# Values laid out in the row order of the states' outputs in a two-block attention and recurrence kernel

## The chip, the cores and the metric

One core of a Trainium2 chip runs the kernel. The metric is the device time of one execution in microseconds. Three executions of the kernel before took 612.57, 614.8 and 619.41 us; the median is 614.8 us.

## The reference, cut to what matters

A first block (cross attention over 64 context rows and 64 own rows, then a small MLP) is followed by a second block with a recurrence. The part that the change touches is the recurrence and the normalisation behind it, for 32 sequences of 64 steps and 256 channels, which are 32 heads of 8:

```python
w = jnp.exp(-jnp.exp(w)).reshape(B, L, H, S)
r, k, v = ...                                  # projections, (B, L, H=32, S=8)
def step(s, inp):
    k_l, v_l, w_l, r_l = inp
    a = k_l[..., :, None] * v_l[..., None, :]
    out = jnp.einsum('bhs,bhst->bht', r_l, faaaa * a + s)
    return a + w_l[..., None] * s, out
y = scan(step, s0, ...)
gm = jnp.mean(y, axis=-1, keepdims=True)       # per head, over its 8 channels
gv = jnp.mean((y - gm) ** 2, axis=-1, keepdims=True)
y = ((y - gm) * jax.lax.rsqrt(gv + EPS)) * gn_w + gn_b
```

The output of a step is the state's part (r against the state) plus a bonus: the sum over a head's keys of r times u times k, times the value v. The mean over a head is taken away from the whole.

## The kernel before, in words

The 32 sequences go in 8 groups of 4 (256 tokens). Three stages are in flight at once: in one pass of `both`, group g0 is in the attention block, group g1 in the first part of the recurrence block, group g2 in the rest. Each engine has its own queue, written out by hand in its own `both`; semaphores tie them, and PSUM banks are shared by a fixed list of uses per bank (`BANK_USES`): a use may fill a bank when the use ahead of it has been freed.

Channels lie on partitions in this part: 128 partitions are 16 heads of 8 channels, and two such halves stand beside each other along the 512 columns (half, sequence, step). A value v of channel t of head n of a half lies on partition 8n + t.

For group g1 the steps are these. TensorE projects v (`proj("v", ...)`, L357); ScalarE copies it to `v_sb` (`keep("v", ...)`, L907). SyncE's queue then issues eight DMAs from SBUF to SBUF (`spread_v`, L310): DMA t reads the 16 partitions of `v_sb` that hold channel t of the 16 heads and writes each of them eight times, so that all 128 partitions of `kv[:, t]` hold the value of channel t of their own head. GpSimd waits for the first four (`first_states(0)`, L1093, a small copy), multiplies the first three by the keys (`keys_by_values`, L1100), does a step for group g2 in between (`xr_low`, L1110, which waits for ScalarE's `part_hi`), multiplies the fourth, then reads the states (`read_state`, L1121), with the second small copy `first_states(1)`, which waits for the other four spreads, behind the first of the reads. VectorE scans the states (`scan`, L1315) and multiplies the last four spreads by the keys itself (L1311). TensorE sums the products over a head's keys (`y_sum`, L599) in two parts; that puts the outputs into another row order in PSUM: the row of channel t and head n is 32·(t mod 4) + 16·(t div 4) + n.

Behind that: ScalarE copies this sum to SBUF (`keep("y", ...)`, L907), TensorE turns the rows back into channel order and takes the mean away in the same product (`y_centred`, L608, matrix `to_heads`), VectorE adds the centred bonus (`y_out`, L1321), ScalarE squares (`y_square`, L916), TensorE averages the squares (`variance`, L618). The centred bonus comes from a product of its own: `bonus_sum` (L591) sums r·u·k over a head, `v_centred` (L586) takes each head's mean from v, ScalarE copies that to `v_c` (L907), VectorE multiplies the two (`bonus_out`, L1299).

On TensorE's queue, in the pass of a middle group, `bonus_sum` and `v_centred` stand ahead of `turn_norm` (L385), `ffn_value` (L376), the first part of `y_sum`, the four `mlp_up` (L507) and the second part of `y_sum`; then come `mlp_down` (L518) in pieces with `y_centred` and `variance` between them.

Of the kernel before, what the change touches and what calls it, by code (L numbers as in the profile page):

```python
# [10 lines left out]
NH1, S = 32, 8  # L11
# [3 lines left out]
P = 128  # L15
# [20 lines left out]
    ["xa", "mix1", "v", "mix4", "g"],  # L36
    ["maa", "mix3", "k", "decay1", "vc", "y"],
    ["rstd", "+mix0", "+r", "+decay2", "+bonus", "+yc", "+var"],
# [9 lines left out]
def build(nc, io):  # L48
# [5 lines left out]
    with ExitStack() as ctx:  # L54
        def sb(name, shape, dt=f32):
            return ctx.enter_context(nc.sbuf_tensor(name, shape, dt))
# [4 lines left out]
        def sem(name):  # L61
            return ctx.enter_context(nc.semaphore(name))
# [21 lines left out]
        ident = sb("ident", [P, P])  # L84
        block = sb("block", [P, P])
        centre = sb("centre", [P, P])
        mean16 = sb("mean16", [P, P // S])
# [69 lines left out]
        k1, r1 = sb("k1", [P, H, GB, L]), sb("r1", [P, H, GB, L])  # L157

        v_sb = sb("v_sb", [P, H * T])

        part_hi, part_lo = sb("part_hi", [P, H, T], f32r), sb("part_lo", [P, H, T], f32r)
        gate = sb("gate", [P, H, T])
        ew = gate[:, :, :].rearrange("p h (b l) -> p h b l", l=L)
        v_c = sb("v_c", [P, H * T])
        ruk, bonus = sb("ruk", [P, H, T]), sb("bonus", [P, H * T])
# [44 lines left out]
        def room(eng, use, g):  # L210

            before = uses_before(use, g)
            if not (isinstance(before, int) and before == 0):
                eng.wait_ge(bank_free[BANK_OF[use][0]], before)

        def taken(eng, use, g):

            eng.wait_ge(bank_free[BANK_OF[use][0]], uses_before(use, g) + 1)

        def filled(ins, use):  # L220
            ins.then_inc(bank_full[BANK_OF[use][0]], 1)
# [25 lines left out]
        s0_done, state_done, rs_done = sem("s0_done"), sem("state_done"), sem("rs_done")  # L247
        sq_done, newton_done, gwide_done = sem("sq_done"), sem("newton_done"), sem("gwide_done")
        z2_done, z_done = sem("z2_done"), sem("z_done")
# [9 lines left out]
        def seqs(ap):  # L259
# [13 lines left out]
                    (decay_w2, "decay_w2"), (wr, "wr"), (wk, "wk"), (wv, "wv"), (wg_in, "wg"), (wo, "wo"),  # L273
                    (fwk, "fwk"), (fwr_in, "fwr"), (fwv, "fwv"), (block, "block"), (mean16, "mean16"),
                    (head_sum, "head_sum"), (to_heads, "to_heads"),
                    (centre, "centre"), (s0, "s0"), (edge, "edge")]

        @blk.sync
        def _(sp):
# [22 lines left out]

            def spread_v(g):

                taken(sp, "v", g)
                for t in range(S):
                    if t in SPREAD_BEHIND:
                        full(sp, SPREAD_BEHIND[t], g)
                    sp.dma_start(kv[:, t, :, :].rearrange("p a l -> p (a l)")[:, 1:H * T],  # L310
                                 v_sb[t::S, 0:H * T - 1].unsqueeze(1).broadcast_to([P // S, S, H * T - 1])
                                 ).then_inc(spread_in[t], 16)
# [36 lines left out]
        def _(pe):  # L349
# [232 lines left out]

            def v_centred(g):
                taken(pe, "v", g)
                room(pe, "vc", g)
                filled(mm(psum("vc")[:, :], centre[:, :], v_sb[:, :], start=True, stop=True), "vc")  # L586

            def bonus_sum(g):
                pe.wait_ge(ruk_done, g + 1)
                room(pe, "bonus", g)  # L590
                filled(mm(psum("bonus")[:, :], block[:, :], ruk[:, :, :], start=True, stop=True), "bonus")  # L591

# [11 lines left out]

            def y_centred(g):
                taken(pe, "y", g)
                room(pe, "yc", g)
                filled(mm(psum("yc")[:, :], to_heads[:, :], y_rows[:, :, :].rearrange("p h t -> p (h t)"),  # L608
                          start=True, stop=True), "yc")

            def variance(g):
                pe.wait_ge(sq_done, g + 1)
                room(pe, "var", g)
                n = P // S
                for t in range(TT):
                    for h in range(H):
                        c = (t * H + h) * n
                        last = mm(psum("var")[:, c:c + n], sq[:, h, t * P:(t + 1) * P], mean16[:, :],  # L618
                                  start=True, stop=True)
                filled(last, "var")  # L620
# [47 lines left out]
            def both(g0, g1, g2):  # L668
# [69 lines left out]
                if b:  # L738
                    if not a: hold(8, 1)
                    bonus_sum(g1)  # L740
                    v_centred(g1)
                if a:
# [51 lines left out]
        def _(act):  # L794
# [109 lines left out]

            def keep(use, dst, g):
                full(act, use, g)
                freed(fn(dst, psum(use)[:, :], ACT.Copy), use)  # L907
# [5 lines left out]

            def y_square(g):
                taken(act, "yc", g)
                fn(sq[:, :, :], yc[:, :, :], ACT.Square).then_inc(sq_done, 1)  # L916

# [40 lines left out]
            def both(g0, g1, g2, par):  # L958
# [46 lines left out]
                if a:  # L1005
                    rms_norm(g0)
                if b:
                    keep("vc", v_c[:, :], g1)
                if a:
# [8 lines left out]
                if b:  # L1018
                    keep("y", y_rows[:, :, :], g1)
                    mg_high(g1)  # L1020
                if a:
                    exp_table()
                if b:
                    y_square(g1)
                    gate_tanh(g1)
# [158 lines left out]
        def _(dve):  # L1184
# [111 lines left out]
            def bonus_out(g):  # L1296
                taken(dve, "vc", g)
                full(dve, "bonus", g)
                freed(tt(bonus[:, :], psum("bonus")[:, :], v_c[:, :], mult), "bonus")  # L1299

# [17 lines left out]
            def y_out(g):  # L1318
                full(dve, "yc", g)
                taken(dve, "bonus", g)  # L1320
                freed(tt(yc[:, :, :].rearrange("p h t -> p (h t)"), psum("yc")[:, :], bonus[:, :], add), "yc")  # L1321

# [182 lines left out]
def shape_constants():  # L1505

    p = np.arange(P)
    same = (p[:, None] // S == p[None, :] // S).astype(np.float32)

    t, n = p // 32 + 4 * (p % 32 // 16), p % 16  # L1510
    to_heads = ((n[:, None] == p[None, :] // S) * ((t[:, None] == p[None, :] % S) - 1 / S)).astype(np.float32)
    sel = np.broadcast_to((p[:, None] % 32 == np.arange(TILES)[None, :])[:, :, None], (P, TILES, P))
    return {
        "ident": np.eye(P, dtype=np.float32),
        "sel": np.ascontiguousarray(sel.astype(np.float32)),
        "block": same,
        "centre": np.eye(P, dtype=np.float32) - same / S,
        "mean16": np.ascontiguousarray((p[:, None] // S == np.arange(P // S)[None, :]).astype(np.float32) / S),
        "head_sum": np.stack([(p[:, None] // S == np.arange(32)[None, :] - 16 * i).astype(np.float32)
                              for i in range(2)], axis=1),  # L1520
        "to_heads": to_heads,
        "parity": np.stack([(p // DH % 2 == i).astype(np.float32) / DH for i in range(2)], axis=1),
    }
# [54 lines left out]
```

## Time and profile before

| | us |
|---|---|
| median of three executions | 614.8 |
| the profiled execution | 615.42 |
| its span, first to last instruction | 613.6 |
| TensorE busy | 544.2 |
| VectorE busy | 404.2 |
| GpSimd busy | 307.8 |
| ScalarE busy | 270.1 |

The profiled execution took 615.42 us, of which 613.6 us lie between its first and its last instruction. The mean granted TensorE clock is 0.954 of full speed. The busy times are sums over stages that have different limits, and TensorE's includes matmuls that only keep it running in the first and the last passes (L666). A pass of a middle group takes about 66 us. What ends a wait is read stage by stage, from the chain of work that ended last and from the order of each engine's instructions in time.

### The profile page before, as it was taken

To read this page: it belongs to the slowest core of one execution; us is meant where nothing else is said; L and a number is where in the kernel's file an instruction comes from. 1 tells how busy PE (TensorE), PEld (TensorE's weight loads), DVE (VectorE), ACT (ScalarE), POOL (GpSimd) and SP (SyncE) were. 2 spreads that over 40 slices of the span, in tenths; PEclk is the share of its full clock that TensorE was granted. 3 is DMA by queue.
4 is the path that set the end of the run, shared out by engine and by line. 5 is a ranking of instruction groups with operands and counts; after the bars stand their busy time and mean duration, and the time that the engine had idled before them with its cause. 6 is when DMAs were issued, how large, how long until landed. Compare 5 with 4: busy or idle time off the path is not lost.

```text
span 613.6 us, 14230 instructions
## 1 busy us (share of the span) xinstructions
PE 544.2 (89%) x5784; PEld 453.9 (74%) x5784; DVE 404.2 (66%) x683; ACT 270.1 (44%) x528; POOL 307.8 (50%) x276
## 2 busy tenths in 40 slices
PE   6888799888999799979998999979997969997786
PEld 6788678677877687768876787768776847876575
DVE  3413528865796659774987479675977497558742
ACT  3247244544653455545563464345553535331012
POOL 3010167615793279507871479327950697039600
PEclk8999879998999799999999799979998998999889
DMA  8801025001502060014102050206000510041000
GB/s 287 303 11 53 2 48 126 26 1 28 113 2 77 0 137 0 17 60 100 37 0 77 21 116 0 78 2 139 1 21 16 113 26 1 19 98 41 1 18 18
DMA packets 21035, 34.24 MB, mean 56 GB/s; under 512 B 2816, under 2 KB 17408, under 8 KB 20864
## 3 DMA queue, kind: packets, MB, share of 16 engines
q1 hardware_dynamic: 20336, 33.21, 21.0%
q8 instruction: 31, 0.51, 0.4%
q10 hardware_dynamic: 656, 0.43, 0.2%
q14 instruction: 12, 0.10, 0.1%
HBM read 14.79 MB, written 2.10 MB: 28 GB/s over the span
## 4 chain that ended last, share of the span: by engine, by line
PE 40%; POOL 19%; DVE 16%; issue 11%; DMA 6%; ACT 5%; SPq 2%; POOLq 1%; ACTq 0%; DVEq 0%
POOL kv L1121 10%; PE quad L518 9%; POOL kv L1100 5%; DMA kv<-v_sb 5%; DVE kv L1315 4%; PE bank L357 4%; PE bank L376 3%; PE bank L549 3%; DVE nmax L1206 3%; PE quad L462 2%; PE quad L465 2%; DVE kv L1311 2%; PE quad L507 2%; PE bank L599 2%; POOL kv L1093 2%
## 5 line engine op out<-in xcount | busy, mean ns | idle before, releaser
L1315 DVE TENSOR_TENSOR_SCAN kv<-w_sh,kv 128x512 f32<-128x512 f32 x64 | 119.6, 1888 | 4.5 <-POOL kv L1100 3.3
L1121 POOL TENSOR_TENSOR kv<-r,kv 128x512 f32<-128x512 f32 x64 | 104.4, 1646 | 22.8 <-DVE kv L1315 22.8
L1106 POOL TENSOR_TENSOR kv<-kv,xa 128x512 f32<-128x512 f32 x32 | 37.0, 1180 | 88.5 <-DVE kv L1280 88.5
L518 PE MATMUL quad<-w,prob_T 128*128 128x256 f32 x256 | 60.2, 384 | 0.0
L518 PEld LDWEIGHTS quad<-w,prob_T 128*128 128x128 f32 x256 | 47.5, 190 | 14.7 <-issue 9.2
L821 ACT ACTIVATE prob_T<-quad,mask_col 128x1024 f32<-128x1024 f32 x32 | 33.9, 1110 | 42.2 <-PE quad L465 42.2
L1083 POOL TENSOR_TENSOR vare<-mv,eps 128x2 f32<-128x2 f32 x16 | 3.2, 202 | 84.5 <-DVE mv L1254 84.5
L1100 POOL TENSOR_TENSOR kv<-k,kv 128x504 f32<-128x504 f32 x32 | 44.7, 1418 | 0.0
L1280 DVE SCALAR_TENSOR_TENSOR kv<-bank,cols,sx 128x256 f32<-128x256 f32 x64 | 25.8, 478 | 23.0 <-PE bank L549 23.0
L1206 DVE TENSOR_REDUCE nmax<-quad 128x8 f32<-128x1024 f32 x32 | 37.7, 1219 | 4.3 <-PE quad L442 4.3
L1264 DVE TENSOR_TENSOR xr<-xc 128x512 f32<-128x512 f32 x8 | 5.5, 692 | 49.2 <-ACT xc L850 49.2
L872 ACT ACTIVATE prob_T<-quad,b 128x256 f32<-128x256 f32 x64 | 26.8, 470 | 22.8 <-PE quad L507 22.8
L1311 DVE TENSOR_TENSOR kv<-k,kv 128x504 f32<-128x504 f32 x32 | 34.9, 1091 | 0.8 <-POOL kv L1093 0.6
L477 PEld LDWEIGHTS quad<-v_one,prob_T 128*64 128x64 f32 x1024 | 31.5, 138 | 3.1 <-issue 2.3
L666 PEld LDWEIGHTS quad<-ones 128*128 128x128 bf16 x492 | 29.9, 101 | 4.1 <-issue 3.2
L477 PE MATMUL quad<-v_one,prob_T 128*64 128x18 f32 x1024 | 32.2, 211 | 0.6 <-ACT prob_T L821 0.6
L462 PE MATMUL quad<-nmax_T,sel 32*128 32x128 f32 x512 | 31.1, 315 | 1.3 <-ACT prob_T L821 1.1
L666 PE MATMUL quad<-ones 128*128 128x128 bf16 x492 | 31.6, 225 | 0.0
L1078 POOL TENSOR_TENSOR h_lo<-h_T,h_hi 128x1024 fp32r<-128x1024 f32 x8 | 18.9, 2358 | 22.8 <-ACT h_hi L944 22.8
L462 PEld LDWEIGHTS quad<-nmax_T,sel 32*128 32x128 f32 x512 | 26.3, 225 | 4.8 <-issue 3.7
L465 PE MATMUL quad<-q_T,k_T 32*128 32x128 f32 x512 | 29.6, 302 | 0.0
L843 ACT ACTIVATE xh<-x,offset,rstd_ln 128x256 f32<-128x256 f32 x32 | 17.4, 593 | 20.9 <-POOL offset L1088 20.9
(199 smaller groups left out, 1337.5 us busy)
## 6 DMA issues: line engine op xcount, KB each, us to landing
kv<-v_sb SPq DMA_DIRECT2D x64, 255.5 KB, 4.9
h_T<-in_h_T SPq DMA_DIRECT2D x8, 512.0 KB, 5.0
x_tok<-in_x SPq DMA_DIRECT2D x8, 256.0 KB, 4.2
out<-o SPq DMA_DIRECT2D x8, 256.0 KB, 2.2
mask_i<-in_mask SPq DMA_DIRECT2D x8, 128.0 KB, 4.2
w<-in_w SPq DMA_DIRECT2D x1, 1024.0 KB, 11.0
sel<-in_sel SPq DMA_DIRECT2D x1, 512.0 KB, 7.9
rows<-in_rows ACTq DMA_DIRECT2D x1, 384.0 KB, 5.2
```

What stands on the lines that cost most here:

```text
L462: mm(quad[:, r, j * P:(j + 1) * P], sel[32 * r:32 * r + 32, 4 * bp + j, :], nmax_T[32 * r:32 * r + 32, :], start=j == 0, stop=False, skip_ ...
L465: last = mm(quad[:, r, j * P:(j + 1) * P], k_T[32 * r:32 * r + 32, h, b, :], q_T[32 * r:32 * r + 32, h, b, :, :], start=False, stop=True, ...
L477: last = mm(psum(f"o{bp}")[L * i:L * i + L, n * SLOT:(n + 1) * SLOT], prob_T[:, 2 * bp + i, r, h * P + par * L:h * P + (par + 1) * L], v_o ...
L518: last = mm(psum(f"mlp{t}")[:, 0:C], hid[:, k, t * P:(t + 1) * P], w2[:, k, :], start=k == 0, stop=k == FC - 1)
L666: mm(bank[b][:, 0:P], ones[:, :], ones[:, :], start=True, stop=True)
L821: fn(prob_T[:, b, :, :], quad[:, :, c:c + H * P], ACT.Exp, bias=mask_col[:, bass.ds(g * GB + b, 1)]).then_inc(exp_done, 1)
L1100: tt(kv[:, t, :, 1:L], k1[:, :, :, 0:L - 1].rearrange("p h b l -> p (h b) l"), kv[:, t, :, 1:L], mult).then_inc(early_kv, 1)
L1106: tt(m, m, xa[:, :, :, 1:L + 1].rearrange("p h b l -> p (h b) l"), add).then_inc(mixed_done, 1)
L1121: tt(states, r1[:, :, :, :].rearrange("p h b l -> p (h b) l"), states, mult).then_inc(rs_done, 1)
L1206: nc.vector.tensor_reduce(nmax[:, r:r + 2, 4 * bp:4 * bp + 4], quad[:, r:r + 2, :].rearrange("p r (j k) -> p r j k", j=4), AX.X, amax, neg ...
L1311: tt(kv[:, t, :, 1:L], k1[:, :, :, 0:L - 1].rearrange("p h b l -> p (h b) l"), kv[:, t, :, 1:L], mult).then_inc(late_kv, 1)
L1315: nc.vector.tensor_tensor_scan(states, w_sh[:, :, :, :].rearrange("p h b l -> p (h b l)"), states, 0.0, mult, add).then_inc(state_done, 1)
```

## The change

Values are projected into the row order of the states' outputs: the columns of the weight `wv` are permuted on the host, so that v of channel t and head n comes out on partition 32·(t mod 4) + 16·(t div 4) + n. Each spread then reads 16 neighbouring partitions in place of 16 partitions that lie eight apart. The bonus is summed straight into this row order (`block_rows` in place of `block`) and multiplied with `v_sb` itself; `v_centred`, its matrix `centre`, its bank use and ScalarE's copy of it go. VectorE adds the bonus to the outputs' rows in place of ScalarE's copy, ahead of the product that turns and centres, and ScalarE copies and squares what that product gives. The next group's copy to `v_sb` waits until the bonus of the group before has been multiplied.

```diff
-    ["maa", "mix3", "k", "decay1", "vc", "y"],
+    ["maa", "mix3", "k", "decay1", "y"],
...
+            def v_row(t):
+                return 32 * (t % 4) + 16 * (t // 4)
...
                     sp.dma_start(kv[:, t, :, :].rearrange("p a l -> p (a l)")[:, 1:H * T],
-                                 v_sb[t::S, 0:H * T - 1].unsqueeze(1).broadcast_to([P // S, S, H * T - 1])
+                                 v_sb[v_row(t):v_row(t) + P // S, 0:H * T - 1].unsqueeze(1).broadcast_to([P // S, S, H * T - 1])
...
-            def v_centred(g):
-                taken(pe, "v", g)
-                room(pe, "vc", g)
-                filled(mm(psum("vc")[:, :], centre[:, :], v_sb[:, :], start=True, stop=True), "vc")
...
-                filled(mm(psum("bonus")[:, :], block[:, :], ruk[:, :, :], start=True, stop=True), "bonus")
+                filled(mm(psum("bonus")[:, :], block_rows[:, :], ruk[:, :, :], start=True, stop=True), "bonus")
...
             def variance(g):
-                pe.wait_ge(sq_done, g + 1)
+                taken(pe, "yc", g)
...
             def keep(use, dst, g):
+                if use == "v" and not first(g):
+                    taken(act, "bonus", g - 1)
...
-            def y_square(g):
-                taken(act, "yc", g)
-                fn(sq[:, :, :], yc[:, :, :], ACT.Square).then_inc(sq_done, 1)
+            def y_keep(g):
+                full(act, "yc", g)
+                fn(yc[:, :, :], psum("yc")[:, :], ACT.Copy)
+                freed(fn(sq[:, :, :], psum("yc")[:, :], ACT.Square), "yc")
...
-                if b:
-                    keep("vc", v_c[:, :], g1)
...
-                    keep("y", y_rows[:, :, :], g1)
                     mg_high(g1)
...
-                    y_square(g1)
+                    y_keep(g1)
...
             def bonus_out(g):
-                taken(dve, "vc", g)
                 full(dve, "bonus", g)
-                freed(tt(bonus[:, :], psum("bonus")[:, :], v_c[:, :], mult), "bonus")
+                freed(tt(bonus[:, :], psum("bonus")[:, :], v_sb[:, :], mult), "bonus")
...
             def y_out(g):
-                full(dve, "yc", g)
+                full(dve, "y", g)
                 taken(dve, "bonus", g)
-                freed(tt(yc[:, :, :].rearrange("p h t -> p (h t)"), psum("yc")[:, :], bonus[:, :], add), "yc")
+                freed(tt(y_rows[:, :, :].rearrange("p h t -> p (h t)"), psum("y")[:, :], bonus[:, :], add), "y")
...
+    q = np.arange(P)
+    v_rows = np.concatenate([h * P + q % 16 * S + q // 32 + 4 * (q % 32 // 16) for h in range(H)])
...
-        "wv": rows_of(l1["Wv"].T)
+        "wv": rows_of(l1["Wv"].T[:, v_rows])
```

## Rows read from the trace of the kernel before

**Rows 1.** Busy time, share of the span and instructions of each engine (page).

```profile
PE 544.2 (89%) x5784; PEld 453.9 (74%) x5784; DVE 404.2 (66%) x683; ACT 270.1 (44%) x528; POOL 307.8 (50%) x276
```

**Rows 2.** The chain that ended last, shares of the span by engine (page).

```profile
PE 40%; POOL 19%; DVE 16%; issue 11%; DMA 6%; ACT 5%; SPq 2%; POOLq 1%; ACTq 0%; DVEq 0%
```

**Rows 3.** That chain in time, one middle pass: start us, length us, what.

```profile
352.02 5.41 DMA kv<-v_sb
...
361.71 1.38 issue
...
387.39 1.92 PE quad L518 x8
```

**Rows 4.** Stretches: length, busy us (instructions) by engine, PE clock, DMA share, GB/s.

```profile
12.00:16.00 4.00, 4.00 (x19) 3.62 (x19) 0.63 (x2) 1.76 (x4) 3.04 (x2) 0.65 1.01 407
...
352.00:360.00 8.00, 8.00 (x134) 6.98 (x133) 3.41 (x7) 6.04 (x13) 6.06 (x6) 1.00 0.99 210
...
546.00:554.00 8.00, 7.78 (x72) 6.41 (x71) 3.16 (x7) 6.12 (x14) 1.27 (x3) 1.00 0.99 211
```

**Rows 5.** DMA issues of the spreads: count, KB each, us to landing (page).

```profile
kv<-v_sb SPq DMA_DIRECT2D x64, 255.5 KB, 4.9
```

**Rows 6.** GpSimd in time, same middle pass: start, length, instruction, idle before it.

```profile
357.68 0.55 POOL L1093 COPY kv<-s 128x32 f32 x1 [1.89 <-DMA kv<-v_sb]
358.16 3.55 POOL L1100 TENSOR_TENSOR kv<-k,kv 128x504 f32<-128x504 f32 x3
363.12 2.29 POOL L1110 TENSOR_TENSOR part_lo<-xr,part_hi 128x512 fp32r<-128x512 f32 x1 [1.41 <-ACT part_hi L927]
365.38 2.00 POOL L1100 TENSOR_TENSOR kv<-k,kv 128x504 f32<-128x504 f32 x1
367.34 2.20 POOL L1121 TENSOR_TENSOR kv<-r,kv 128x512 f32<-128x512 f32 x1
369.48 1.18 POOL L1093 COPY kv<-s 128x32 f32 x1
```

**Rows 7.** GpSimd in time, first and last group.

```profile
94.91 0.24 POOL L1093 COPY kv<-s 128x32 f32<-128x32 f32 x1 [2.72 <-DMA kv<-v_sb]
...
100.95 2.06 POOL L1121 TENSOR_TENSOR kv<-r,kv 128x512 f32<-128x512 f32 x1 [1.23 <-DVE kv L1315]
...
552.73 0.24 POOL L1093 COPY kv<-s 128x32 f32<-128x32 f32 x1 [7.23 <-DMA kv<-v_sb]
...
556.95 2.18 POOL L1110 TENSOR_TENSOR part_lo<-xr,part_hi 128x512 fp32r<-128x512 f32 x1
```

**Rows 8.** TensorE in time, same middle pass as rows 6.

```profile
373.49 1.02 PE L591 MATMUL bank<-ruk,block 128*128 128x512 f32 x2
374.35 1.02 PE L586 MATMUL bank<-v_sb,centre 128*128 128x512 f32 x2
375.25 0.65 PE L385 MATMUL quad<-ident,prob_T 128*128 128x128 f32 x4
...
386.32 1.07 PE L599 MATMUL bank<-kv,head_sum 128*32 128x512 f32 x8 [0.35 <-POOL kv L1121]
```

**Rows 9.** ScalarE and VectorE in time, behind the second part of `y_sum`.

```profile
387.45 0.60 ACT L907 ACTIVATE yc<-bank 128x512 f32<-128x512 f32 x1 [0.61 <-PE bank L599]
...
390.21 0.69 DVE L1321 TENSOR_TENSOR yc<-bank,bonus 128x512 f32<-128x512 f32 x1 [3.35 <-PE bank L608]
...
390.93 0.63 ACT L916 ACTIVATE ruk<-yc 128x512 f32<-128x512 f32 x1 [0.65 <-DVE yc L1321]
```

**Rows 10.** Stretches around two idle times of TensorE, columns as in rows 4.

```profile
500.90:506.20 5.30, 0.02 (x1) 0.00 (x0) 5.17 (x5) 1.60 (x6) 5.22 (x5) 1.00 0.00 0
...
506.40:509.70 3.30, 3.30 (x10) 2.82 (x11) 2.54 (x4) 2.44 (x4) 3.30 (x3) 0.50 0.00 0
...
556.40:559.20 2.80, 0.04 (x2) 0.02 (x1) 2.80 (x2) 0.00 (x0) 2.80 (x3) 1.00 0.00 0
559.20:562.00 2.80, 2.80 (x22) 2.37 (x23) 1.88 (x2) 0.60 (x1) 2.80 (x2) 1.00 0.00 0
```

More of the change, by code:

```diff
@@ L84, in build @@
         ident = sb("ident", [P, P])
-        block = sb("block", [P, P])
-        centre = sb("centre", [P, P])
+        block_rows = sb("block_rows", [P, P])
         mean16 = sb("mean16", [P, P // S])
@@ L163, in build @@
         ew = gate[:, :, :].rearrange("p h (b l) -> p h b l", l=L)
-        v_c = sb("v_c", [P, H * T])
         ruk, bonus = sb("ruk", [P, H, T]), sb("bonus", [P, H * T])
@@ L247, in build @@
         s0_done, state_done, rs_done = sem("s0_done"), sem("state_done"), sem("rs_done")
-        sq_done, newton_done, gwide_done = sem("sq_done"), sem("newton_done"), sem("gwide_done")
+        newton_done, gwide_done = sem("newton_done"), sem("gwide_done")
         z2_done, z_done = sem("z2_done"), sem("z_done")
@@ L273, in build @@
                     (decay_w2, "decay_w2"), (wr, "wr"), (wk, "wk"), (wv, "wv"), (wg_in, "wg"), (wo, "wo"),
-                    (fwk, "fwk"), (fwr_in, "fwr"), (fwv, "fwv"), (block, "block"), (mean16, "mean16"),
+                    (fwk, "fwk"), (fwr_in, "fwr"), (fwv, "fwv"), (mean16, "mean16"),
                     (head_sum, "head_sum"), (to_heads, "to_heads"),
-                    (centre, "centre"), (s0, "s0"), (edge, "edge")]
+                    (block_rows, "block_rows"), (s0, "s0"), (edge, "edge")]
         @blk.sync
@@ L740, in both @@
                     bonus_sum(g1)
-                    v_centred(g1)
                 if a:
@@ L1515, in shape_constants @@
         "sel": np.ascontiguousarray(sel.astype(np.float32)),
-        "block": same,
-        "centre": np.eye(P, dtype=np.float32) - same / S,
+        "block_rows": np.ascontiguousarray((p[:, None] // S == p[None, :] % 16).astype(np.float32)),
         "mean16": np.ascontiguousarray((p[:, None] // S == np.arange(P // S)[None, :]).astype(np.float32) / S),
@@ L1563 @@
         "decay_w1": rows_of(l1["decay_w1"]), "decay_w2": np.tile(l1["decay_w2"], (P // DD, 1)),
-        "wr": rows_of(l1["Wr"].T), "wk": rows_of(l1["Wk"].T), "wv": rows_of(l1["Wv"].T), "wg": rows_of(l1["Wg"].T),
+        "wr": rows_of(l1["Wr"].T), "wk": rows_of(l1["Wk"].T), "wv": rows_of(l1["Wv"].T[:, v_rows]), "wg": rows_of(l1["Wg"].T),
         "wo": rows_of(l1["Wo"].T), "fwk": rows_of(l1["fWk"].T), "fwr": rows_of(l1["fWr"].T),
```

## The prediction

> **What bounds the kernel now.** I read four views in this order. The busy times come first [rows 1]: TensorE is busy 89% of the span, which tempts one to pay out every removed matmul in full. The chain that ended last corrects that [rows 2]: TensorE holds 40% of it, GpSimd, VectorE and the DMAs together 41%. In order of time [rows 3] a middle pass runs so: TensorE up to the projection of v, then the spreads of v, then GpSimd and VectorE with the states, and only at 387.39 TensorE again with `mlp_down`. So between the copy to `v_sb` and the second `y_sum`, TensorE's work is not the path; the spreads are on it. The order on GpSimd [rows 6] and TensorE [rows 8] confirms both ends: GpSimd's first copy waited 1.89 us for the DMA, and the second `y_sum` waited 0.35 us for GpSimd. Six of the eight groups (second to seventh) look like this; the first and the last differ [rows 7]. The stretches [rows 4] say what bounds the spreads themselves: all sixteen DMA engines are busy (share 0.99), but they move 210 GB/s, while at the same share they moved 407 GB/s when weights came in at the start. Something makes each engine run at half its rate when it reads sixteen rows of `v_sb`.
>
> **The change part by part: what is removed.** `v_centred` is two matmul passes of TensorE, 1.02 us a group, 8.2 us in all [rows 8]. It lies in the covered stretch: behind it stands `turn_norm`, which already waits for other engines (0.65 us of it start at 375.25, behind VectorE's `v_out` and ScalarE's `rms_norm`), and behind that the 0.35 us wait for GpSimd [rows 8]. I cost its going at 0; without that cover it would be a gain of up to 8.2 us. ScalarE's copy to `v_c`, of the form of the 0.60 us copy in [rows 9], stands ahead of a step that waits for `turn_norm`: also 0. The wait of the next group's copy to `v_sb` for the product with the bonus costs 0: that product ends before `y_out` runs at 390.21 [rows 9], the next copy is some 26 us later (one pass of 66 us behind 350); ScalarE's exponentials behind it don't move.
>
> **The outputs' path.** Before, behind `y_sum`: copy 0.60, `y_centred`, add 0.69, square 0.63 [rows 9]. After: add 0.69, `y_centred`, copy 0.60, square 0.63. The same four steps in another order. The first lies under 1.92 us of `mlp_down` [rows 3], so 0.69 for 0.60 is free. The last two now run on one engine from the end of `y_centred` (390.2) to about 391.5, where the square ended at 391.56 before [rows 9]. I take 0; bounds ±0.1 us a group, the differences between these durations, ±0.8 us in all.
>
> **What is moved: the source rows of the spreads.** This is the term that counts. Each of the 64 spreads [rows 5] keeps its bytes and its packets, but its sixteen engines no longer read sixteen rows that lie eight apart over all 128 partitions; they read sixteen neighbours. No row shows that pattern. At best the rate stays 210 GB/s or rises to the 407 of the loads. In the other direction [rows 4] show that reading few rows already cost one halving; with the rows crowded into an eighth of the partitions I take one more, 105 GB/s, as the next step of the only effect that the rows show. Keeping on, a quarter (52 GB/s) is the far bound.
>
> The Trainium skill, page "SBUF — State Buffer", section "Door 1: The DMA port swizzle", has DMA bandwidth go by how many of SBUF's sixteen DMA ports the partitions reach, four neighbouring partitions to a port; by its table rows eight apart reach eight ports and sixteen neighbours four, measured there at 104 GB/s. The 210 GB/s of [rows 4] agree with eight ports; by its figure the first four spreads would take 10.06 us, an estimate from that page.
>
> From rows: four spreads are 4 × 255.5 KB = 1.047 MB [rows 5], at 210 GB/s 4.98 us, at half that rate 9.96. So the fourth lands 4.98 us later, the eighth 9.97 later. For a middle pass on [rows 6]: first copy 357.68 → 362.66; the three products (3.55, from 0.48 behind the copy) end at 366.69; `xr_low`, whose input came at 363.12 and for which GpSimd idled 1.41, now starts at once and ends at 368.95; the fourth product then ends at 370.95 where it ended at 367.38. The delay is 4.98 − 1.41 = 3.57 us. The second copy needs the eighth spread: it lands at about 362.5 now (4.98 behind the fourth), so at 372.5; the read ahead of the copy ends at 373.1. It holds, barely. Everything behind it (the scans of VectorE that wait for this copy, the reads, both `y_sum`, then TensorE's queue with `mlp_down` and the next pass) moves by 3.57, since the second `y_sum` has been waiting for GpSimd already. Six groups: 21.4 us. Bounds 3.0 (VectorE may get through its own steps in the wait) and 4.98 (no idle is absorbed).
>
> First group [rows 7]: no `xr_low`; 1.23 us of idle ahead of the read absorb part, 3.75 us; the second copy would wait for the eighth spread as well, up to 6.8. I take 4.5. Last group: the copy at 552.73, then no idle up to 556.95, so the full 4.98.
>
> **TensorE's clock.** With `v_centred` gone and `turn_norm` moved by 3.57, TensorE idles from 374.51 to about 378.82, 4.3 us, in the second to sixth group. In the seventh it idled 5.3 us, and the 3.3 us behind that ran at a granted clock of 0.50, 1.2 GHz; behind 2.8 us in the last group it stayed at 1.00 [rows 10]. Half the clock over 3.3 us loses 1.65 us of work, less the 0.35 of slack at `y_sum`: 1.3 a group, 6.5 us for five. 4.3 lies midway between both rows, so I take half, 3.3 us; bounds 0 and 6.5.
>
> **Sum.** 615.4 + 21.4 + 4.5 + 5.0 + 3.3 = 649.6 us against the profiled execution. The median of the runs is 0.6 lower, so 649 us. SyncE's queue is held some 10 us longer a group; behind the spreads stands the store of the group before last, which is ready only when `out` has run behind `y_out`, some 30 us after the first spread [rows 9]: 0.
>
> **The rivals.**
>
> *The place of the rows doesn't matter.* The halved rate would come from something else in these transfers, say their destination or SBUF to SBUF as such, and the spreads land as now. For it: bytes, packets and destination are untouched. Against it: the other full-share stretch in the rows is twice as fast, and reading few rows is what sets the spreads apart from it. Then nothing is slower: 615 us, or 614 if the slack of `y_sum` comes back in places. The point from which this decides: a delay under 1.41 us vanishes in GpSimd's idle ahead of `xr_low` [rows 6], so the spreads must keep over 4.98 / 6.39, 78% of their rate, 164 GB/s.
>
> *Partly.* At two thirds, 140 GB/s, the fourth spread lands 2.5 us later; 1.1 a middle group, about 2.5 each for the first and the last: 626 us.
>
> *It crowds further.* If eight engines come to read the same few neighbours at a time, a quarter rate: the eighth spread lands 29.9 us later, 392.4, and the second copy that began at 369.48 waits for it: 23 us a group, 184 in all, 799 us; at a third it is 12.9 us a group, about 718. For it: a full share today says that nothing is in reserve. Against it: the sixteen rows are still sixteen, and today's loss is just a factor of two.
>
> **How the numbers follow.** Half rate: 0.65. Unchanged: 0.11. Partly: 0.08. Crowded further: 0.16. The likeliest gives 649 us, with its own range of 640 (3.0 a middle group, no loss of clock) to 662 (4.98 a group, clock lost throughout). To leave out no more than two in ten, the range goes down to 612, which takes in the unchanged case and the partial one: 612 to 662. About 1% is what a measurement of this kernel can tell from no change. Faster by more than that: 0.02, the unchanged case with all of TensorE's 8.2 us; same: 0.10; slower: 0.88.
>
> **What would show it.** In the stretch of the spreads the share stays near 1 and the rate falls to about 105 GB/s, with the time from issue to landing up from 4.9 to some 8 or 9 us. GpSimd's idle ahead of its first copy grows from 1.89 to about 6.9 us, that ahead of `xr_low` goes, the second copy starts some 3.6 us later against the first spread. TensorE's idle moves ahead of `turn_norm`. The forecast fails if the rate stays at 210, and is too low if GpSimd's second copy comes to wait for the DMA.

## The result and the profile after

| | before | after |
|---|---|---|
| median of six executions, us | 616.16 | 634.11 |
| smallest to largest, us | 612.57 to 619.41 | 627.83 to 639.75 |
| profiled execution (span), us | 615.42 (613.6) | 636.63 (634.7) |
| mean granted clock of it | 0.954 | 0.938 |

The changed kernel is slower: the ratio is 1.0266, with a 95% interval of 1.0196 to 1.0337. The ratio goes by the executions that count as fast, and so leaves out the longest of after (639.75 us), without which its median is 632.55 us, 16.4 above before. The direction and the cause were as forecast. The size was not: 34.2 us were forecast, 18.0 came between the medians in the table and 21.2 between the profiled executions.

Busy times and the chain's shares from the page of after answer [rows 1] and [rows 2]:

```profile
PE 547.7 (86%) x5768; PEld 459.9 (72%) x5768; DVE 399.8 (63%) x683; ACT 264.6 (42%) x520; POOL 306.0 (48%) x276
...
PE 40%; POOL 18%; DMA 11%; issue 10%; DVE 9%; SPq 6%; ACT 5%; POOLq 0%; DVEq 0%; ACTq 0%
```

No engine had more work to do: TensorE ran 16 matmuls fewer, and its busy time is 3.5 us longer with 79 us of the span at half clock (a granted clock of 0.50) where before had 56. The DMAs' share of the chain went from 6% to 11%, SyncE's queue from 2% to 6%. The chain of one middle pass of after (start, length, what), the answer to [rows 3]:

```profile
359.08 0.61 ACT v_sb L906
359.70 0.58 SPq L312
...
362.95 8.95 DMA kv<-v_sb
...
380.51 1.30 POOL kv L1118
381.81 1.12 POOL kv L1090
...
398.62 1.06 PE bank L596 x8
399.69 1.92 PE quad L520 x8
```

The DMA piece has grown from 5.41 to 8.95 us. Two stretches of 8 us in which the spreads run, in a middle pass and in the last (columns as in [rows 4], which they answer), and the page's line on the spreads, for [rows 5]:

```profile
361.00:369.00 8.00, 8.00 (x116) 6.92 (x113) 2.71 (x7) 5.87 (x11) 4.36 (x4) 1.00 0.93 106
...
563.00:571.00 8.00, 7.78 (x62) 6.32 (x61) 3.16 (x7) 6.15 (x14) 0.20 (x1) 1.00 0.94 107
```

```profile
kv<-v_sb SPq DMA_DIRECT2D x64, 255.5 KB, 7.2
```

The engines are still 93% busy and move 106 GB/s where they moved 210. That is the half rate that was forecast. It agrees with the Trainium skill, page "SBUF — State Buffer", section "Door 1: The DMA port swizzle", whose figure for four ports is 104 GB/s.

GpSimd in the same pass of after, in order of time, answers [rows 6]:

```profile
372.15 0.24 POOL L1090 COPY kv<-s 128x32 f32 x1 [6.71 <-DMA kv<-v_sb]
372.32 4.10 POOL L1097 TENSOR_TENSOR kv<-k,kv 128x504 f32<-128x504 f32 x3
376.38 2.20 POOL L1107 TENSOR_TENSOR part_lo<-xr,part_hi 128x512 fp32r<-128x512 f32 x1
378.55 2.00 POOL L1097 TENSOR_TENSOR kv<-k,kv 128x504 f32<-128x504 f32 x1
380.51 1.30 POOL L1118 TENSOR_TENSOR kv<-r,kv 128x512 f32<-128x512 f32 x1
381.76 1.17 POOL L1090 COPY kv<-s 128x32 f32 x1
```

The first of the eight spreads was issued at 350.00 before (first line) and at 359.70 after (second line):

```profile
350.00 8.44 SPq L310 DMA_DIRECT2D kv<-v_sb  x8
...
359.70 14.88 SPq L312 DMA_DIRECT2D kv<-v_sb  x8
```

Counted from there, the first copy starts at 7.68 before and 12.45 after (4.77 later), `xr_low` 3.56 later, its idle of 1.41 gone, the fourth product and the first read of the states 3.47 later. Up to here it is the forecast of 3.57. Then the read takes 1.30 us where it took 2.20, so the second copy is 2.58 later, and the second `y_sum`, at 36.32 before [rows 8] and 38.92 after, 2.60. VectorE beside it shows what changed, first in before, then in after:

```profile
363.13 5.33 DVE L1315 TENSOR_TENSOR_SCAN kv<-w_sh,kv 128x512 f32<-128x512 f32 x3
368.38 0.66 DVE L1222 TENSOR_TENSOR prob_T<-quad,x_tok 128x512 f32<-128x512 f32 x1
368.96 1.66 DVE L1315 TENSOR_TENSOR_SCAN kv<-w_sh,kv 128x512 f32<-128x512 f32 x1
```

```profile
373.45 6.22 DVE L1311 TENSOR_TENSOR_SCAN kv<-w_sh,kv 128x512 f32<-128x512 f32 x3 [2.10 <-POOL kv L1097]
379.59 0.66 DVE L1219 TENSOR_TENSOR prob_T<-quad,x_tok 128x512 f32<-128x512 f32 x1
380.58 2.31 DVE L1311 TENSOR_TENSOR_SCAN kv<-w_sh,kv 128x512 f32<-128x512 f32 x1 [0.34 <-POOL kv L1097]
```

Before, GpSimd's read (367.34 to 369.54) started 0.9 us behind VectorE's third scan and was the long one, 2.20 us; the fourth scan took 1.66. After, the read starts 0.07 us ahead of the fourth scan, the read takes 1.30 and the scan 2.31. In both, the one that starts second is the longer one. (The scan at 372.46 of before, beside small steps of GpSimd only, took 1.23.) The second copy on GpSimd stands behind the read, so the 0.9 us that the read no longer takes is gained on the path.

TensorE after, in the same pass, answers [rows 8]; then the outputs' path, ScalarE and VectorE, answers [rows 9]:

```profile
380.39 0.47 PE L423 MATMUL quad<-qkv_hi,h_hi 128*128 128x256 f32 x2 [1.96 <-DVE prob_T L1219]
...
386.23 1.02 PE L588 MATMUL bank<-ruk,block_rows 128*128 128x512 f32 x2
387.52 0.65 PE L387 MATMUL quad<-ident,prob_T 128*128 128x128 f32 x4 [0.27 <-ACT prob_T L834]
...
398.62 1.06 PE L596 MATMUL bank<-kv,head_sum 128*32 128x512 f32 x8 [0.38 <-POOL kv L1118]
...
401.45 1.02 PE L606 MATMUL bank<-yc,to_heads 128*128 128x512 f32 x2
```

```profile
399.75 0.69 DVE L1317 TENSOR_TENSOR yc<-bank,bonus 128x512 f32<-128x512 f32 x1 [0.61 <-PE bank L596]
```

```profile
402.51 0.60 ACT L915 ACTIVATE yc<-bank 128x512 f32<-128x512 f32 x1
403.00 0.59 ACT L916 ACTIVATE ruk<-bank 128x512 f32<-128x512 f32 x1
```

The second `y_sum` waits 0.38 us for GpSimd, as it waited 0.35 before. From the end of that sum to the end of the square it took 4.17 us before (387.39 to 391.56) and takes 3.91 after (399.68 to 403.59).

First and last group of after on GpSimd, for [rows 7]:

```profile
100.11 0.24 POOL L1090 COPY kv<-s 128x32 f32<-128x32 f32 x1 [7.40 <-DMA kv<-v_sb]
...
106.31 2.18 POOL L1118 TENSOR_TENSOR kv<-r,kv 128x512 f32<-128x512 f32 x1
...
573.95 0.24 POOL L1090 COPY kv<-s 128x32 f32<-128x32 f32 x1 [10.75 <-DMA kv<-v_sb]
...
578.17 2.18 POOL L1107 TENSOR_TENSOR part_lo<-xr,part_hi 128x512 fp32r<-128x512 f32 x1
```

Worked out in this way for all eight groups (start of the first spread to start of the second `y_sum`, and from there to the next group's first spread or the end), the profiled executions differ by:

| us | before | after | after − before | forecast |
|---|---|---|---|---|
| ahead of the first spread | 87.0 | 87.9 | +0.9 | |
| spread to `y_sum`, first group | 33.7 | 37.3 | +3.6 | +4.5 |
| the same, six middle groups | 217.1 | 233.0 | +15.9 (2.4 to 3.0 each) | +21.4 |
| the same, last group | 34.4 | 37.7 | +3.4 | +5.0 |
| `y_sum` to next spread, eight | 241.3 | 238.8 | −2.5 | |
| TensorE's clock | | | within the rows above | +3.3 |

### The profile page after: what moved, and what is told of

Same layout as the page of the kernel before. It is cut to its first block, busy times and chain, and to the rows that moved or that the text cites. A ratio compares the mean times of both kernels' runs of the same rounds, so it can differ in the third digit from the quotient of the medians.

```text
span 634.7 us, 14163 instructions
## 1 busy us (share of the span) xinstructions
PE 547.7 (86%) x5768; PEld 459.9 (72%) x5768; DVE 399.8 (63%) x683; ACT 264.6 (42%) x520; POOL 306.0 (48%) x276
## 3 DMA queue, kind: packets, MB, share of 16 engines
q1 hardware_dynamic: 20192, 33.14, 27.6%
## 4 chain that ended last, share of the span: by engine, by line
PE 40%; POOL 18%; DMA 11%; issue 10%; DVE 9%; SPq 6%; ACT 5%; POOLq 0%; DVEq 0%; ACTq 0%
DMA kv<-v_sb 10%; PE quad L520 9%; POOL kv L1118 8%; POOL kv L1097 5%; PE bank L378 4%; SPq L312 3%; PE bank L359 3%; PE quad L509 3%; DVE kv L1311 2%; PE bank L551 2%; PE bank L596 2%; PE quad L464 2%; PE bank L537 2%; PE quad L467 2%; SPq L328 2%
## 5 line engine op out<-in xcount | busy, mean ns | idle before, releaser
L1311 DVE TENSOR_TENSOR_SCAN kv<-w_sh,kv 128x512 f32<-128x512 f32 x64 | 128.8, 2032 | 20.6 <-POOL kv L1097 19.5
L1118 POOL TENSOR_TENSOR kv<-r,kv 128x512 f32<-128x512 f32 x64 | 99.0, 1562 | 21.6 <-DVE kv L1311 21.6
L1097 POOL TENSOR_TENSOR kv<-k,kv 128x504 f32<-128x504 f32 x32 | 48.8, 1547 | 0.0
L1090 POOL COPY kv<-s 128x32 f32<-128x32 f32 (+1 forms) x16 | 10.3, 646 | 59.5 <-DMA kv<-v_sb 59.5
L1235 DVE TENSOR_TENSOR x<-quad,x 128x256 f32<-128x256 f32 x16 | 6.8, 425 | 37.8 <-PE quad L520 37.8
```

What stands on the lines that cost most here:

```text
L1097: tt(kv[:, t, :, 1:L], k1[:, :, :, 0:L - 1].rearrange("p h b l -> p (h b) l"), kv[:, t, :, 1:L], mult).then_inc(early_kv, 1)
L1118: tt(states, r1[:, :, :, :].rearrange("p h b l -> p (h b) l"), states, mult).then_inc(rs_done, 1)
L1311: nc.vector.tensor_tensor_scan(states, w_sh[:, :, :, :].rearrange("p h b l -> p (h b l)"), states, 0.0, mult, add).then_inc(state_done, 1)
```

## The experiments

The theory: all of the loss comes from the rows that the spreads read, through the fourth spread of a group. The rivals: the reordered outputs' path or the added wait costs as well; the late eighth spread is what counts; the removed product gives something back; the rest is TensorE's clock.

**The crowding alone.** The kernel before, with its spreads reading sixteen neighbours.

```diff
-  ... v_sb[t::S, 0:H * T - 1] ...
+  ... v_sb[v_row(t):v_row(t) + P // S, 0:H * T - 1] ...     # v_row as in the change
```

> The kernel before with one thing of the change alone: each spread reads sixteen neighbouring rows of v_sb (rows 32*(t mod 4) + 16*(t div 4) on) in place of rows eight apart; the values are not rearranged to fit, so the states are computed from wrong values. Theory A (the crowded source rows are the whole loss): the rate in a spread's stretch falls from 210 to about 110 GB/s, the fourth spread lands some 4.6 us later, and the time is that of the changed kernel, 3% above before, some 630 to 637 us. Theory B (the loss comes from the reordered outputs' path or from the wait ahead of the copy to v_sb): the spreads slow down but the time stays within 1% of before.

634.68 us, ratio 1.0279 [1.0224, 1.0335], against 1.0266 for the whole change. A stretch of its spreads:

```profile
362.50:370.50 8.00, 8.00 (x114) 6.89 (x112) 2.65 (x7) 5.81 (x11) 4.44 (x4) 1.00 0.94 107
```

This one edit reproduces the slowdown; nothing else in the change adds to it that these intervals can tell.

**Everything but the crowding.** Two kernels take the other side: the change with the source rows put back to eight apart, and the change with another row order, channel t of head n on row 32·(t mod 4) + 2n + (t div 4), so that a spread reads every second row of 32.

```diff
-  ... v_sb[v_row(t):v_row(t) + P // S, 0:H * T - 1] ...
+  ... v_sb[t::S, 0:H * T - 1] ...
```

> The changed kernel with the source rows of the spreads alone put back to eight apart (so the states are computed from wrong values); all else is the change. Theory A: the time of before, 612 to 618 us. Theory B: near 634 us.

```diff
-                return 32 * (t % 4) + 16 * (t // 4)
+                return 32 * (t % 4) + t // 4
...
-  ... v_sb[v_row(t):v_row(t) + P // S, 0:H * T - 1] ...
+  ... v_sb[v_row(t):v_row(t) + 31:2, 0:H * T - 1] ...      # wv, block_rows, head_sum, to_heads in the same order
```

> The changed kernel with the row order of the outputs interleaved: channel t of head n on row 32*(t mod 4) + 2n + (t div 4), so that a spread reads every second row over 32 partitions; the constants follow, the result is the reference's. Theory A with sharing by groups of four neighbouring rows (the port rule of the page on SBUF of the Trainium skill gives eight ports for this, as for rows eight apart): the rate is back at 210 GB/s and the time at that of before, 612 to 617 us. Theory A with a rate that goes by the extent of the rows (32 partitions lie between 16 and 128): about 140 to 160 GB/s, 620 to 628 us. Theory B: it stays near 634 us.

The first took 613.68 us, ratio 0.9897 [0.9833, 0.9962], the second 612.17 us, 0.9907 [0.9871, 0.9943]. A stretch of the spreads of the second:

```profile
347.78:355.78 8.00, 8.00 (x116) 6.92 (x114) 2.72 (x5) 5.87 (x11) 6.35 (x7) 1.00 0.96 236
```

Sixteen rows over 32 partitions give 236 GB/s, more than sixteen over all 128 (210). So it isn't how far the rows reach in all; it is that they lie side by side. Both kernels came out about 1% below before, and the spreads of the first are no faster (210 GB/s in a middle pass): this needed an explanation, which the clock gives further down.

**The removed product.** Before without `v_centred` and the copy of it, and the every-second-row kernel with the product of the bonus done twice.

```diff
-                    v_centred(g1)
...
+                if use == "v" and not first(g):
+                    taken(act, "bonus", g - 1)
...
-                    keep("vc", v_c[:, :], g1)
...
-  ... psum("bonus")[:, :], v_c[:, :], mult) ...
+  ... psum("bonus")[:, :], v_sb[:, :], mult) ...
```

> The kernel before without v_centred and without the copy to v_c; the bonus is multiplied with v_sb as it is, so the mean of the bonus is not taken away, and the next copy to v_sb waits for that product as in the changed kernel. The prediction's step (TensorE's 1.02 us a group lie in a covered stretch): within 0.5% of before. If removed TensorE work were paid out in full: 8 us faster, 607 us. If the added wait cost something: slower than before.

```diff
+                mm(psum("bonus")[:, :], block_rows[:, :], ruk[:, :, :], start=True, stop=True)
                 filled(mm(psum("bonus")[:, :], block_rows[:, :], ruk[:, :, :], ...
```

> The kernel with every second row as source, with the product of bonus_sum done twice in a row, so that TensorE's work has the length that it had with v_centred. The prediction's step (that work lies in a covered stretch): within 0.5% of the kernel with every second row, about 612 us. If removed TensorE work is paid out in full: 8 us more, 620 us. A difference in between that goes with the granted clock (in the runs so far the span lies on one line, about 589 us plus 0.39 us for each us at half the clock, for before and for all kernels without the crowding) would speak for the clock as the only way in which that product counts.

612.79 us, 0.9822 [0.9751, 0.9892], and 611.29 us, 0.9906 [0.9864, 0.9947]. The first alone looks like a gain and misses its 0.5%; its two quickest executions ran at a granted clock of 0.965 and 0.968, those of before beside it at 0.930 to 0.949. The second puts the 1.02 us a group back and stays where the kernel without it was (0.9907): the product is covered, as costed, and the first one's gain isn't the product's.

**Which spread counts.** The kernel before with only a part of its spreads crowded: the late four, the first four, the fourth alone.

```diff
-  ... v_sb[t::S, 0:H * T - 1] ...
+  ... (v_sb[t::S, 0:H * T - 1] if t < 4 else v_sb[v_row(t):v_row(t) + P // S, 0:H * T - 1]) ...   # late four
+  (... if t >= 4 else ...)                                                               # first four
+  (... if t != 3 else ...)                                                               # the fourth alone
```

> The kernel before with the last four spreads of a group alone reading neighbouring rows (the values don't fit, as in the run with all eight). The eighth then lands some 4 to 5 us later, at about 17 us behind the first issue; GpSimd's second copy, which needs it, starts at 19.5. If the path goes through the landing of the fourth alone: within 0.7% of before. If the eighth, or the time for which the transfers run, counts: 1.5 to 3% slower.

> The kernel before with the first four spreads of a group alone reading neighbouring rows. If the path goes through the landing of the fourth: it lands some 4.6 us later and the time is that of the run with all eight crowded, 2.3 to 3.2% above before. If the late four carry a share of the loss: clearly less than that.

> The kernel before with the fourth spread of a group alone reading neighbouring rows: it lands about 1.2 us later. The prediction's step that GpSimd's idle ahead of part_lo (1.41 us) swallows a shorter delay: within 0.7% of before, and that idle shrinks to about 0.2 us. If a delay is passed on in full: 1.2 us a group, 10 us, 1.6% slower.

617.39 us, 1.0001 [0.9955, 1.0046]; 640.54 us, 1.0415 [1.0344, 1.0487]; 610.94 us, 0.9898 [0.9840, 0.9957]. With the late four crowded the eighth lands 17.2 us after the first issue, and the second copy at 19.5 doesn't wait for it: no loss. With the first four crowded it is worse than with all eight, and above its range of 2.3 to 3.2%. A middle group's first copy on GpSimd there, whose first spread was issued at 361.04:

```profile
374.59 0.24 POOL L1096 COPY kv<-s 128x32 f32 x1 [7.76 <-DMA kv<-v_sb]
```

It starts at 13.55, against 12.45 with all eight crowded: the fourth lands at 13.3 for 12.2, though it was issued as early (3.27 for 3.25). That I had not reckoned with. How the late spreads do this is not shown; between 372.04 and 374.04, just before that landing, the engines were busy for 61% only. With the fourth alone crowded it lands 1.3 us later (8.7 for 7.4), less than the 1.41 of idle ahead of `xr_low`. That idle goes, and GpSimd's second copy comes at 18.32 behind the first issue, earlier than before (19.48). Still a middle group loses 0.5 us from spread to `y_sum`, and all eight lose 5 us (290.4 for 285.2). So the idle did not swallow the delay whole: VectorE's steps, now beside GpSimd's products, take longer (the mask's 1.18 for 0.28), its `prob_T` comes at 19.38 for 18.38, and TensorE's queue behind it reaches the second `y_sum` without waiting for GpSimd. That this kernel is faster all the same, 1.0% where 0.7% was the limit, goes with the clock, which stood at 0.97.

**The clock.** From the second `y_sum` to the next first spread the chain runs mostly through TensorE. In all these kernels that stretch, behind each of the first six groups, takes 27.6 to 28.0 us when the granted clock stays at 1.00, and 28.8 to 32.0 us when part of it runs at 0.50. To level the clock, matmuls of L666's kind, whose results nothing uses, were put on TensorE's queue where it idles between two passes: into the every-second-row kernel, before and after.

```diff
+                    if a:
+                        room(pe, "mix2", g1)
+                        hold(10, 7)
                     turn_xa(g1)
...
+                    if b: hold(6, 7)
                     scores(1, g0)
...
+                    if a: hold(16, 7)
                     maa(g1)
...
+                    if b: hold(10, 7)
                     turn_max(g0)
...
+                    if a: hold(6, 7)
                     mixes(g1)
```

> The kernel of e2 (values on every second row, the reference's result) with some 48 matmuls of the kind of L666 a pass that write nothing used, put on TensorE's queue where it idles between two passes (ahead of turn_xa, scores(1), maa, turn_max and mixes), so that its clock is not lowered there. Theory (what is left of e2's difference to before is time at the lower granted clock, not path; each us at 1.20 GHz has cost 0.37 to 0.39 us of span in all runs so far): the time at half clock falls from about 59 us to 30 or less, the stretch from a group's second y_sum to the next group's first spread goes to 27.6 to 28.5 us in every pass, and the span to about 600 to 604 us. Rival (the matmuls stand in the path, or the clock isn't what lengthens these stretches): 612 us or more, stretches as in e2.

> The kernel before with the same idle-time matmuls as in e8_second_row_holds, nothing else changed. Theory (before and e2 have the same path, the 0.9% between them is clock): within 0.4% of e8_second_row_holds, about 601 to 605 us, the time at half clock down from 70 us to 30 or less. Rival (every second row really shortens the path, by the spreads' 210 to 236 GB/s or by the missing centring product): slower than e8_second_row_holds by 0.9% or more, as without these matmuls.

> The kernel after with the same idle-time matmuls as in e8_second_row_holds, nothing else changed: what the crowded rows cost with the clock levelled. Theory (the crowding costs path, 2.4 us for a middle group and 3.5 for the first and the last, 17 to 23 us in all, and no clock): 18 to 23 us above e10_before_holds, about 622 us. Rival (a part of the 2.7% is clock lost in longer idle times of TensorE, as the prediction had it with 3.3 us): the difference to e10_before_holds shrinks to under 16 us.

597.30 us, 0.9631 [0.9583, 0.9680]; 597.42 us, 0.9636 [0.9589, 0.9683]; 625.70 us, 1.0089 [1.0055, 1.0122]. The stretch from `y_sum` to the next spread of one middle pass, before without and with these matmuls (the eighth column is the clock):

```profile
386.32:416.41 30.09, 26.74 (x283) 21.24 (x287) 20.01 (x49) 12.81 (x25) 8.58 (x11) 0.89 0.14 41
```

```profile
339.53:375.86 36.33, 35.51 (x364) 29.99 (x360) 29.42 (x34) 20.31 (x41) 30.41 (x24) 1.00 0.27 58
375.86:403.49 27.63, 27.08 (x331) 22.24 (x335) 19.99 (x49) 12.81 (x25) 8.59 (x11) 1.00 0.15 44
```

30.09 us at 0.89 become 27.63 at 1.00. Before and the every-second-row kernel now stand 0.1 us apart, at 19 and 18 us of half clock: most of the 1% between them was clock, and the faster spreads, the missing product and the other parts of the change together shorten the path by about 1 us at most. These two are the fastest versions, 3.6 to 3.7% below before. The third missed its range: 28.3 us above before with the same matmuls, where 18 to 23 were expected. Its profiled execution spent 45 us at half clock against 19 there, part of it behind longer idle times of TensorE, such as this one in the first group:

```profile
100.55:105.82 5.27, 0.00 (x0) 0.03 (x1) 5.27 (x5) 0.11 (x1) 5.27 (x3) 0.69 0.51 76
105.82:109.30 3.48, 3.48 (x16) 3.48 (x17) 3.38 (x3) 1.37 (x5) 3.40 (x5) 0.50 0.62 224
```

So a last kernel fills these idle times too.

```diff
+                    if b:
+                        room(pe, "y", g1)
+                        hold(80 if first(g1) else 28, 5)
                     v_proj(0, n0)
...
-                    if b and not a: hold(60, 1)
+                    if b and not a: hold(150, 1)
                     ffn_recept(g2)
...
+                    if b:
+                        room(pe, "y", g1)
+                        hold(75 if final(g0) else 26, 5)
                     turn_norm(g0)
```

> The kernel of e11_after_holds (the kernel after, with matmuls of L666's kind that write nothing used in TensorE's idle time between passes) with more of the same matmuls where the late spreads make TensorE idle: ahead of v_proj(0) (28 a pass, 80 in the first group, where it idled 1.9 and 5.3 us), ahead of turn_norm (26, 75 in the seventh group, idle of 1.8 and 5.0 us) and ahead of the last group's ffn_recept (150 in place of 60, idle of 6.1 us). e11_after_holds came out 28 us above e10_before_holds where 18 to 23 were expected, with 45 us at half clock against 19. Theory (what is above the path of 2.4 us a middle group and about 3.5 for the first and the last is clock lost in these longer idle times): the time at half clock falls to about 20 us and the time to 615 to 620 us, 18 to 22 above e10_before_holds. Rival (the 28 us are path): no change, 624 to 628 us.

624.55 us, 1.0141 [1.0084, 1.0198]. The clock went where it should, to 0.985 with 19 us at half clock, as in the levelled before; the time hardly moved, on another chip. It missed the 615 to 620 of the theory and fell into the rival's range: most of the 28 us are path. One middle pass of it, spread to `y_sum` and on to the next spread:

```profile
352.29:391.21 38.92, 37.82 (x416) 32.74 (x412) 29.15 (x34) 19.71 (x40) 29.57 (x24) 1.00 0.40 54
391.21:418.84 27.63, 27.08 (x334) 22.38 (x337) 19.95 (x49) 12.61 (x25) 8.66 (x11) 1.00 0.17 44
```

Against the levelled before (36.33 and 27.63 above) a middle pass costs 2.59 us more, all of it between spread and `y_sum`. Over the eight groups of both profiled executions it is 5.1 for the first, 15.3 for the six middle ones and 4.5 for the last, 24.9 us, and 24.96 between their times (623.18 and 598.22). Part of the 5.1 may come from the added matmuls: with them the third spread of the first group is issued 2.76 us behind the first (2.20 in the levelled before, 1.35 and 1.32 without them).

## Why the prediction was wrong in size

- **Half rate of the spreads.** Right: 210 to 106 GB/s. The fourth spread lands 12.2 us after the first issue for 7.4, 4.6 later to a forecast 4.98. The eighth was forecast 9.97 later and is 7.7 later (19.8 for 12.1): it lands 7.6 behind the fourth, not 9.96, and in stretches of the transfer outside the one shown the rate was above 106 (178 GB/s from 370.70 to 371.70). From issue to landing it is 7.2 us, where 8 or 9 were forecast. The 106 GB/s exclude the rival that crowds further; the crowding alone excludes that the place of the rows doesn't matter.
- **"Everything behind it … moves by 3.57."** This is the step that failed most, the term of 21.4 us for the six middle groups. 3.57 is right up to the read of the states (3.47). It assumed that the steps behind keep their lengths; the read took 1.30 for 2.20 and 2.6 was passed on. The six groups cost 15.9 us, 15.3 with the clock levelled. My lower bound of 3.0 was too high. The same assumption fails the other way with the fourth spread alone crowded, where a delay below 1.41 cost 0.5 us a group by way of VectorE.
- **First and last group.** 4.5 forecast, 3.6 measured and 5.1 at a level clock; 4.98 forecast, 3.4 and 4.5. In the last group the idle ahead of the copy was read as if the fourth spread landed there as early as elsewhere; before, the copy started 8.76 after the first issue, so the delay is 3.5 (12.23).
- **`v_centred`, the outputs' path, the added wait.** All costed at 0. The doubled product bears out the first; the levelled pair (597.30 with the change's other parts and every second row, 597.42 without) bears out their sum. One reason for the first was misread: in [rows 8] no idle stands ahead of `turn_norm`, so it did not wait yet; the cover is the 0.35 us that the second `y_sum` waits for GpSimd.
- **TensorE's clock, +3.3.** This term failed too: it was too big. Inside the groups the lower clock cost some 0.6 us (the 15.9 less the 15.3); outside them, where nothing was forecast, after took 1.6 us less than before. The idle of 4.3 us, compared with [rows 10], did not form ahead of `turn_norm`: in the second to fifth group it came in two parts, 1.7 to 2.0 us ahead of `v_proj(0)` (L423), behind VectorE's late `prob_T`, and 0.3 to 1.8 ahead of `turn_norm`. After the first of them the pass shown ran 381.30 to 384.70 at half clock. Its way from spread to `y_sum` was 38.92 against 38.74 in a pass without, and those 0.18 us stand already in the first copy, 12.45 for 12.28 behind the first issue; the levelled kernel needs 38.92 too. So the half clock cost nothing there:

```profile
378.44:380.39 1.95, 0.00 (x0) 0.03 (x1) 1.81 (x2) 0.11 (x1) 1.95 (x2) 1.00 0.07 19
...
381.30:384.70 3.40, 3.40 (x19) 3.40 (x18) 3.24 (x2) 0.00 (x0) 3.40 (x4) 0.50 0.00 0
```

- **What the sum left out.** The clock of before itself. At a level clock the change costs 25.0 us between the profiled executions (27.1 between the medians, from two chips); as it stands, 21.2 and 18.0. Before lost more at its pass changes than after did: the stretches from `y_sum` to the next spread held 39 us at half clock before and 31 after, and took 2.5 us less. What decides in which pass the clock falls was not settled.

The forecast of 34.2 less 5.5 (middle groups), 0.9 and 1.6 (first and last), and 4.9 (−1.6 in place of +3.3 outside the groups' spreads) is, but for rounding, the 21.2 of the profiled executions.

## What to carry to other kernels

Count how many of the rows that a DMA reads from SBUF lie side by side. Keep them spread out, or choose every second row; do not give that up for a removed matmul that another wait covers. When a transfer gets later, follow the delay engine by engine and give each step behind it the length that it will have beside its new neighbour, not the one in the old trace. Before two versions that differ by 1% are ranked, compare their time at half clock; filling TensorE's idle time was worth 3.6% here, more than any part of the change.

## What was not expected of the hardware

- Sixteen rows, every second of 32, were read at 236 GB/s, eight apart over 128 at 210, sixteen neighbours at 106, each at a share of 0.93 to 0.99. By the Trainium skill, page "SBUF — State Buffer", section "Door 1: The DMA port swizzle", the first two reach eight ports and the third four: the trace agrees on the halving. Why the first two differ by 12% stays open.
- With the late four spreads at the old rate, the crowded fourth landed at 13.3 us instead of 12.2, at the same time of issue. Why stays open.
- A GpSimd read took 1.30 or 2.20 us and a VectorE scan 1.66 or 2.31 in the passes shown. The read was long where it started 0.9 us behind a scan, the scan where it started 0.07 us behind the read.
- Take as time at half clock twice the span times what its mean granted clock lacks to 1. From execution to execution of one kernel, for before and each kernel with the rows apart and no added matmuls, a us more of it went with 0.35 to 0.39 us more time; from before to the levelled before it was 23.2 us for 57, or 0.41.
